# A graph layer on one core: ScalarE scales the source rows of 12 units, and another order of slots ahead of the first gather

### What is the reference?

```python
def gnn(feat, W, b, src, dst):
    degs = segment_sum(ones, dst, num_segments=N)
    norm = maximum(degs, 1.0) ** (-0.5)
    edge_in = concatenate([feat[dst], feat[src]], axis=-1)
    msg = edge_in @ W.T + b
    msg = (norm[src] * norm[dst])[:, None] * msg
    return segment_sum(msg, dst, num_segments=N)
h = maximum(layernorm(x), 0.0)     # eps 1e-5
out = x + gnn(h, W, b, src, dst)   # dst is sorted
```

### Which lines change?

The source rows of units 4 to 7, 10 to 13, 18 to 20 and 27 are scaled by ScalarE as it moves them from the bank, tile by tile, and VectorE does not scale those units; ScalarE waits for the scales first. The slots of counting, norms, statistics, checks and splits are others, the splits are listed one by one, and the norm parts are written in other groups. GpSimd's list code is the same in four functions that stand elsewhere among the centring of rows, except for the gaps between blocks, which take one wide subtraction where there were eleven narrow ones.

```diff
 @@ constants
-    SPLIT_FROM = 6
-    SPLITS_TO = [min(max(0, u - 1), max(0, (u - SPLIT_FROM) * 13 // 10)) for u in range(NU + 1)]
-    SPLITS = [list(range(SPLITS_TO[u], SPLITS_TO[u + 1])) for u in range(NU)]
-    SPLITS.append(list(range(SPLITS_TO[NU], NU + 2)))
-
-    CUT_AT = {2: 0, 8: 1, 11: 2, 14: 3}
-    HOT_AT = {3: 1, 9: 2, 12: 3}
-    COUNT_END = {1: 0, 7: 1, 10: 2, 13: 3}
-    TURN_END = {3: 0, 9: 1, 12: 2, 15: 3}
-    DEG_AT = {4: 0, 10: 1, 13: 2, 16: 3}
-    NORM_AT = {5: 0, 11: 1, 14: 2, 17: 3}
-    STATS_AT = {0: 1, 1: 2, 4: 3, 6: 4, 7: 5, 8: 6}
-    BASE_AT, CHECK_REL_AT, CHECK_AT, SUM_AT, FLAG_END = 0, 7, 14, 20, 22
+    SPLIT_AT = [6, 7, 8, 11, 13, 14, 16, 17, 17, 18, 18, 19, 19, 20, 21, 21, 22, 23, 24, 24, 24, 25, 26, 26, 27, 28, 28, 28, 28, 28]
+    SPLITS = [[e for e in range(NU + 2) if SPLIT_AT[e] == u] for u in range(NU + 1)]
+
+    DIRECT = (4, 5, 6, 7, 10, 11, 12, 13, 18, 19, 20, 27)
+    SCALED_TO = [sum(1 for e in range(u) if e not in DIRECT) for u in range(NU + 1)]
+
+    COUNT_END = {1: 0, 5: 1, 11: 2, 17: 3}
+    CUT_AT = {4: 0, 7: 1, 12: 2, 19: 3}
+    HOT_AT = {4: 1, 10: 2, 17: 3}
+    TURN_END = {4: 0, 7: 1, 13: 2, 20: 3}
+    DEG_AT = {4: 0, 8: 1, 15: 2, 20: 3}
+    NORM_AT = {6: 0, 11: 1, 18: 2, 23: 3}
+    STATS_AT = {0: (1, 2, 3), 5: (4,), 12: (5,), 14: (6,)}
+    PARTS_AT = {6: ((0, 2),), 12: ((2, 3),), 21: ((3, 4), (4, 6)), 24: ((6, 7),)}
+    BASE_AT, CHECK_REL_AT, CHECK_AT, SUM_AT, FLAG_END = 0, 1, 10, 21, 24
...
 @@ GpSimd: the same list code in four functions; the gaps in fewer operations
-            link(U.tensor_tensor(gaps[:, :, 0:GP], bases, offs[:, :, 0:GP], ALU.subtract))
-            U.memset(gaps[:, :, GP:GP + 1], FAR)
-            for q in range(GP - 1, 0, -1):
-                link(U.tensor_tensor(gaps[:, :, q:q + 1], gaps[:, :, q:q + 1], gaps[:, :, q - 1:q], ALU.subtract))
+            def block_gaps():
+                link(U.tensor_tensor(ahead[:, :, 0:GP], bases, offs[:, :, 0:GP], ALU.subtract))
+                U.tensor_copy(gaps[:, :, 0:1], ahead[:, :, 0:1])
+                U.memset(gaps[:, :, GP:GP + 1], FAR)
+                U.tensor_tensor(gaps[:, :, 1:GP], ahead[:, :, 1:GP], ahead[:, :, 0:GP - 1], ALU.subtract)
...
+            means(0)
+            centred_rows(0)
+            means(1)
             pool.wait_ge(dst_ready, 1)
             U.tensor_tensor(rel, dstT[:, :], rel, ALU.subtract).then_inc(rel_ready, 1)
+            variances(0)
             means(2)
+            centred_rows(1)
+            means(3)
             centred_rows(2)
             centred_rows(3)
             variances(1)
+            list_places()
+            means(4)
+            block_columns()
+            block_gaps()
+            centred_rows(4)
+            means(5)
             variances(2)
+            centred_rows(5)
+            nodes_of_places()
             means(6)
+            variances(3)
             centred_rows(6)
...
 @@ ScalarE
                     act.wait_ge(transformed, k + 1)
+                    if u in DIRECT:
+                        act.wait_ge(scale_ready, PASS_OF[u] // 2 + 1)
+                        moved = YZ[k % 3][:, 0:2 * n * D].rearrange("p (t k d) -> p t k d", k=2, d=D)
+                        A_.copy(zall[:, t:t + n, :], moved[:, :, 0, :])
+                        for i in range(n):
+                            last = A_.activation(xall[:, t + i, :], moved[:, i, 1, :], ACT.Copy, scale=scale[:, t + i:t + i + 1])
+                        last.then_inc(transformed_out, 1)
+                        continue
...
             def high_part(u):
                 t, n = UNITS[u]
-                act.wait_ge(h_scaled, u + 1)
+                if u in DIRECT:
+                    act.wait_ge(transformed_out, HALVES_TO[u + 1])
+                else:
+                    act.wait_ge(h_scaled, SCALED_TO[u + 1])
...
 @@ VectorE
-                    if e < NU:
+                    if e < NU and e not in DIRECT:
                         scale_rows(e)
```

More of the change, by code:

```diff
@@ L232, in gnn_layer @@
         first_i, beyond = rel.bitcast(i32), rel[:, 0:S * GP].rearrange("p (s k) -> p s k", k=GP)
-        passed = rel[:, 0:S * (GP + 1)].rearrange("p (s k) -> p s k", k=GP + 1)
+        passed, ahead = (rel[:, i * S * (GP + 1):(i + 1) * S * (GP + 1)].rearrange("p (s k) -> p s k", k=GP + 1) for i in range(2))
         AW = HI * P // 2
@@ L610, in variances, with list_places @@
                 U.tensor_tensor(var[:, s], var[:, s], dif[:, s], ALU.add).then_inc(var_ready, 1)
[L612 to L615, removed]
+            places = in_steps(rel2)[:, :, NR * GR:K]
+            bases = in_steps(base)[:, :, NR * GR:K]
+            def list_places():
+                pool.wait_ge(base_ready, 1)
+                U.tensor_tensor(rel2[:, 0:CS].rearrange("p (r k) -> p r k", k=GR), dstT[:, 0:CS].rearrange("p (r k) -> p r k", k=GR),
+                                base[:, 0:CS:GR].unsqueeze(2).broadcast_to([P, N1, GR]), ALU.subtract)
+                for i in range(NR):
+                    U.tensor_tensor(in_steps(rel2)[:, :, GR * i:GR * (i + 1)], in_steps(dstT)[:, :, GR * i:GR * (i + 1)],
+                                    in_steps(base)[:, :, GR * i:GR * i + 1].broadcast_to([P, S, GR]), ALU.subtract)
+                for c0, k in TAIL:
+                    U.tensor_tensor(rel2[:, c0:c0 + k], dstT[:, c0:c0 + k], base[:, c0:c0 + 1].broadcast_to([P, k]), ALU.subtract)
+                link(U.tensor_tensor(places, in_steps(dstT)[:, :, NR * GR:K], bases, ALU.subtract))
@@ new lines, in block_columns @@
+            def block_columns():
+                U.memset(offs[:, :, 0:1], 0.0)
+                link(U.tensor_tensor(span, span, bases, ALU.subtract))
+                for q in range(GP):
+                    link(U.tensor_tensor(offs[:, :, q + 1:q + 2], offs[:, :, q:q + 1], span[:, :, q:q + 1], ALU.add))
+                link(U.tensor_tensor(offs, offs, nodes[:, 0:GP + 1].unsqueeze(1).broadcast_to([P, S, GP + 1]), ALU.add))
+                U.tensor_copy(off_i[0:1, :].rearrange("p (s k) -> p s k", k=GP), offs[0:1, :, 0:GP])
+                pool.wait_ge(rel_checked, 1)
+                U.tensor_tensor(beyond, places, span, ALU.subtract).then_inc(places_ready, 1)
@@ new lines, in block_gaps, with nodes_of_places @@
+            def block_gaps():
[3 more added lines that the diff above has]
+                U.tensor_tensor(gaps[:, :, 1:GP], ahead[:, :, 1:GP], ahead[:, :, 0:GP - 1], ALU.subtract)
+            def nodes_of_places():
+                pool.wait_ge(outside_ready, 1)
+                link(U.tensor_scalar(passed, offs, place[:, 0:1], None, ALU.is_le))
+                link(U.tensor_tensor(passed, passed, gaps, ALU.mult))
+                U.tensor_scalar(RB[:, 0:N1], base[:, 0:CS:GR], place[:, 0:1], None, ALU.add)
+                RBs = RB[:, N1:N1 + S * (NR + 1)].rearrange("p (s i) -> p s i", i=NR + 1)
+                U.tensor_scalar(RBs[:, :, 0:NR], in_steps(base)[:, :, 0:NR * GR:GR], place[:, 0:1], None, ALU.add)
+                for i, (c0, k) in enumerate(TAIL):
+                    U.tensor_scalar(RB[:, N1 + S * (NR + 1) + i:N1 + S * (NR + 1) + i + 1], base[:, c0:c0 + 1], place[:, 0:1], None, ALU.add)
+                RBp = RBs[:, :, NR:NR + 1]
+                link(U.tensor_tensor(RBp, passed[:, :, 0:1], passed[:, :, 1:2], ALU.add))
+                for q in range(2, GP + 1):
+                    link(U.tensor_tensor(RBp, RBp, passed[:, :, q:q + 1], ALU.add))
+                U.tensor_scalar(RBp, RBp, place[:, 0:1], None, ALU.add).then_inc(lists_done, 1)
@@ L617, in _ @@
+            means(0)
+            centred_rows(0)
+            means(1)
             pool.wait_ge(dst_ready, 1)
             U.tensor_tensor(rel, dstT[:, :], rel, ALU.subtract).then_inc(rel_ready, 1)
+            variances(0)
             means(2)
+            centred_rows(1)
+            means(3)
             centred_rows(2)
-            pool.wait_ge(base_ready, 1)
-            U.tensor_tensor(rel2[:, 0:CS].rearrange("p (r k) -> p r k", k=GR), dstT[:, 0:CS].rearrange("p (r k) -> p r k", k=GR),
-                            base[:, 0:CS:GR].unsqueeze(2).broadcast_to([P, N1, GR]), ALU.subtract)
@@ L626, in _ @@
[L626 to L632, removed]
@@ L633, in _ @@
-            link(U.tensor_tensor(places, in_steps(dstT)[:, :, NR * GR:K], bases, ALU.subtract))
-            means(3)
             centred_rows(3)
             variances(1)
[L638 to L642, removed]
@@ L643, in _ @@
-            U.tensor_copy(off_i[0:1, :].rearrange("p (s k) -> p s k", k=GP), offs[0:1, :, 0:GP])
-            pool.wait_ge(rel_checked, 1)
-            U.tensor_tensor(beyond, places, span, ALU.subtract).then_inc(places_ready, 1)
-            link(U.tensor_tensor(gaps[:, :, 0:GP], bases, offs[:, :, 0:GP], ALU.subtract))
-            U.memset(gaps[:, :, GP:GP + 1], FAR)
-            for q in range(GP - 1, 0, -1):
-                link(U.tensor_tensor(gaps[:, :, q:q + 1], gaps[:, :, q:q + 1], gaps[:, :, q - 1:q], ALU.subtract))
```

(23 more changed lines are left out.)

### What did one profiled run look like?

The page is one execution under the profiler, slowest core; times in us unless marked ns, Lnnn a source line. Parts: engine busy times, 40 slices in busy tenths (PEclk is TensorE's granted clock), DMA queues, the critical chain, the costliest instruction groups (busy, mean ns, idle before and its releaser), DMA issues.

```text
span 1522.4 us, 27755 instructions
## 1 busy us (share of the span) xinstructions
PE 1377.6 (90%) x8258; PEld 816.9 (54%) x8258; DVE 915.4 (60%) x1957; ACT 858.6 (56%) x1726; POOL 1117.4 (73%) x1181
## 2 busy tenths in 40 slices
PE   6676499999999999999999999999999999999997
PEld 4555155555555555555555555555555555555554
DVE  8987755655556565656565655555565556565643
ACT  4448555555566555655665566555665556556550
POOL 5773477777777777777777777777777777777775
PEclk9869799999999999999999999999999999999999
DMA  8116733333333333333333333333333333333332
GB/s 216 48 59 180 188 85 94 93 94 89 100 90 93 90 94 94 92 92 93 95 94 93 90 99 88 95 90 98 90 93 89 95 93 94 95 92 97 89 95 77
DMA packets 119510, 149.42 MB, mean 98 GB/s; under 512 B 21964, under 2 KB 101516, under 8 KB 119166
## 3 DMA queue, kind: packets, MB, share of 16 engines
q0 software_dynamic: 50256, 104.06, 27.1%
q1 hardware_dynamic: 69104, 43.57, 10.5%
HBM read 124.99 MB, written 22.56 MB: 97 GB/s over the span
## 4 chain that ended last, share of the span: by engine, by line
PE 74%; DVE 13%; ACT 5%; issue 3%; POOL 3%; ACTq 1%; DMA 1%; POOLq 0%; DVEq 0%; SPq 0%
PE bank L1428 39%; PE bank L1419 18%; PE bank L1408 11%; PE bank L1439 5%; DVE XE L1183 3%; ACT XE L843 2%; POOL XE L682 2%; DVE XE L1178 2%; DVE HB L932 2%; DVE XE L1163 2%; DVE XE L1177 1%; DVE XE L1179 1%; ACTq L838 1%; DVE HB L921 1%; ACT XE L740 1%
## 5 line engine op out<-in xcount | busy, mean ns | idle before, releaser
L682 POOL DMA_INDIRECT XE<-table,srci x1047 | 1024.9, 979 | 359.4 <-issue 293.9
L843 ACT CAST XE<-bank 128x462 f32 (+1 forms) x1548 | 767.4, 581 | 553.3 <-PE bank L1419 552.9
L1428 PE MATMUL bank<-HB,XE 128*128 128x387 bf16 x4214 | 805.5, 327 | 1.2 <-ACT XE L843 1.2
L1428 PEld LDWEIGHTS bank<-HB,XE 128*128 128x128 bf16 x4214 | 409.1, 97 | 293.4 <-ACT XE L843 1.4
L1419 PE MATMUL bank<-XE 128*128 128x462 bf16 (+1 forms) x1548 | 401.3, 358 | 73.6 <-DVE XE L1163 67.2
L1163 DVE TENSOR_SCALAR XE<-XE,rel 128x1372 bf16<-128x1372 f16 x516 | 303.9, 603 | 247.3 <-PE bank L1419 245.7
L1419 PEld LDWEIGHTS bank<-XE 128*128 128x128 bf16 x1548 | 147.0, 97 | 236.3 <-DVE XE L1163 75.3
L1408 PE MATMUL bank<-XE 128*128 128x387 bf16 x1047 | 217.4, 328 | 3.9 <-DMA XE<-table,srci 3.9
L1177 DVE COPY XE<-bank 128x129 f32<-128x129 f32 x131 | 37.9, 289 | 294.3 <-PE bank L1408 287.4
L1148 DVE TENSOR_TENSOR XE<-bank,rel 128x1536 bf16<-128x1536 f32 x88 | 152.7, 1735 | 0.0
L1408 PEld LDWEIGHTS bank<-XE 128*128 128x128 bf16 x1047 | 101.3, 97 | 77.8 <-DMA XE<-table,srci 6.6
(11 more groups left out here) (155 smaller groups left out, 463.2 us busy)
## 6 DMA issues: line engine op xcount, KB each, us to landing
XE<-table,srci POOLq DMA_INDIRECT x1047, 2.7
XE<-in_x SPq DMA_DIRECT2D x97, 64.0 KB
XE<-own_rows SPq DMA_DIRECT2D x97, 64.0 KB
out_nodes<-XE SPq DMA_DIRECT2D x97, 64.0 KB, 1.7
table<-HB SPq DMA_DIRECT2D x4, 1358.0 KB, 13.2
XE<-in_x SPq DMA_DIRECT2D x6, 896.0 KB, 11.0
own_rows<-XE SPq DMA_DIRECT2D x5, 896.0 KB, 3.8
table<-HB SPq DMA_DIRECT2D x6, 388.0 KB, 7.4
```

What stands on the lines that cost most here:

```text
L682: pool.indirect_dma_start(G[:, n % SLOTS, :], None, table3[:, :], bass.IndirectOffsetOnAxis(ap=srci[:, c0 + j:c0 + j + 1], axis=0)).then_i ...
L843: A_.copy(A[s % 2][:, h0:h1, bass.ds(column, W14)], BUILD[i][:, 0:(h1 - h0) * W14].rearrange("p (h w) -> p h w", w=W14)).then_inc(counts_m ...
L1428: last = T.matmul(DENSE[s % 2][:, 0:3 * (D + 1)], A[s % 2][:, h, :], H3[:, h, 0:3 * (D + 1)], start=(h == 0), stop=(h == HI - 1), skip_gro ...
```

### How long did it take before?

| | us |
|---|---|
| median of 3 runs | 1524.86 |
| lowest, highest | 1522.65, 1526.35 |
| profiled execution, its own time | 1524.35 |
| its span | 1522.4 |
| busy PE, DVE, ACT, POOL | 1377.6, 915.4, 858.6, 1117.4 |
| share of PE in the chain that ended last | 74% |

### What was predicted before the run?

The prediction took TensorE to set the pace behind the first gather, so an earlier first gather was the gain: 18 us minus 4 and 2 us is 12 us, and 1524.9 - 12 = 1513 us, between 1503 and 1522.

### Faster or slower?

The edit saved 0.7% of the run time.

| | before | changed |
|---|---|---|
| median of 4 runs on the same chip | 1524.09 us | 1513.09 us |
| lowest, highest | 1522.65, 1526.35 | 1513.01, 1514.02 |
| profiled execution, its span | 1522.4 | 1511.3 |

The ratio is 0.993 with a 95% interval of 0.9918 to 0.9943: faster by 0.7%, some 11 us.

A forecast was written before the change was run, and what follows sets the result against it.

The forecast's parts named there:

- Lists near 105 us: GpSimd's node lists, ahead of the first gather: forecast done near 105 us, through less GpSimd work and an earlier check.
- 18 of 24 us: Ahead of the first gather: earlier lists give up to 24 us; DMA engines and ScalarE's queue let perhaps 18 us through.
- the late splits: Last slot ahead of the gathers: five split entries where there were three, forecast to cost 2 us.
- about 10 us of GpSimd work: GpSimd's gaps between blocks, ahead of the lists: three operations for eleven remove about 10 us.
- The late check: ScalarE's check, for which GpSimd waits 9.47 us before the lists: moved to slot 10 instead of 14.
- Scaling on ScalarE, minus 4 us: ScalarE ahead of the gathers: about 7 us of extra work over 41 tiles, of which 4 us were subtracted.
- A direct half unit: One copy and two scaled moves on ScalarE ahead of the gathers: forecast 0.92 us against 0.59 us.
- VectorE's 8 us of scalings: VectorE ahead of the gathers: loses twelve scalings, about 8 us, with no term in the final sum.
- The stall behind the norms: ScalarE awaits scales before freeing the bank, stalling TensorE: first gather 4 us later, 1529 us; slower by over 0.2%: 0.11.
- TensorE sets the pace behind the first gather: Gather stage: TensorE, with unchanged code, sets the pace, so only the first gather's start matters.
- The sum: Time to the first gather: 18 us gained, minus 4 us for ScalarE and 2 us for splits, is 12 us.

### Why was the prediction right in its number, and where its steps missed?

**The outcome and its main cause.** The kernel went from 1524.1 to 1513.1 us. The main cause is the other order of slots, by which GpSimd's node lists are done at 100.7 us instead of 129.1 us, so that moving, splitting and storing of the late units start earlier. The order and GpSimd's new list code alone, with no scaling on ScalarE, gave 1514.8 us against 1522.0 us on the same chip, and the first gather at 156.5 us instead of 169.7 us. With ScalarE's check alone put back from slot 10 to slot 14 of the changed kernel, the lists came 11.4 us later, the first gather 5.8 us later, and the time was 1518.7 us against 1522.0 us. The other 16.9 us by which the lists became earlier came without the move of the check; which of the moved tasks brought them was not taken apart. What the new order did in all shows on VectorE: it was busy for 143.3 of the first 169 us before, for 146.3 of the first 156 us with the order alone, and for 141.9 of the first 152 us in the changed kernel.

**Lists near 105 us: near.** They were done at 100.7 us. The prediction let 18 of 24 us through to the first gather and took off 2 us for the late splits, 16 us. Without the scaling on ScalarE the lists were done at 102.6 us and the first gather came 13.2 us earlier, so this part of the sum was some 3 us too high. What the late splits cost was not taken apart.

**Why they were earlier: half wrong.** The prediction had about 10 us of GpSimd work removed by three operations in place of eleven. With the eleven narrow subtractions back in the changed kernel nothing was lost: the lists were done at 100.1 us, and the time was 10.6 us below the kernel before (1511.6 against 1522.2 us on the same chip), where the changed kernel was 11.0 us below. The eleven took 4.93 us there, and a wait of GpSimd behind them shrank from 7.94 to 3.94 us. In the kernel before, ten of them took 0.3 to 0.4 us each and one took 11.55 us, beside a VectorE that ran two-byte compares and other work with hardly a break. "15.29 us in eleven operations" was read as their work; it was mostly one stall. The shortest, median and longest duration of that line (283, 287 and 11552 ns) show it. The late check, the prediction's other reason, is confirmed: 11.4 us at the lists.

**Scaling on ScalarE, minus 4 us: wrong in sign.** A direct half unit took 0.91 us on average against the 0.92 us forecast, so the price of one was right; ScalarE's busy time ahead of the gathers rose by 4.9 us (91.1 to 96.0 us), not by about 7. But VectorE's 8 us of scalings were left out of the sum, and they weigh more: with the direct scaling on top of the new order the first gather came 3.5 us earlier (156.5 to 153.0 us), and on the old order 2.5 us earlier (169.7 to 167.2 us). There the time, 1520.8 us against 1522.0 us, was not measurably different.

**The stall behind the norms: small.** The forecast's way to a slower kernel was that ScalarE waits for the scales. It waited 5.7 us in all, in two waits; no run took these waits apart.

**TensorE sets the pace behind the first gather: wrong.** This is the step that fails outright. With half of the dense matmuls left out (2064 of 327 ns) the kernel took 1520.9 us, against 1522.0 us for the kernel before and some 11 us less for the changed one, and TensorE waited 161.3 us for gathers in place of 8.1 us. With VectorE's wide compares made narrow, and all matmuls kept, it took 1487.6 us, against 1522.2 us for the kernel before on the same chip, its gathers 1.2616 us apart. What sets the end is GpSimd's issue of 1047 gathers, one after the other, 1.2889 us apart, and then some 10 us. TensorE's 91% is work that just fits beside it, with little to spare: at 1.2616 us TensorE no longer waited for any gather.

**Errors that cancelled: the number is partly luck.** The sum had 12 us at the first gather and all of it at the end. At the first gather the order brought 13.2 us where the sum had 16, and the scaling 3.5 us where it had minus 4, so 16.7 us were measured; at the last gather it was 11.3 us: 4.7 us more than the sum, then 5.4 us given back. The gather stretch was 1342.8 and 1343.2 us in the two kernels with the old order, and 1347.1, 1348.2, 1348.7 and 1348.7 us in the four kernels with the new one that leave nothing out, wherever their first gather lay between 150.7 and 158.8 us. So it is not the earlier start that costs. Of the 5.4 us, 4.2 us are the 4 ns by which each gather is longer (949 to 953 ns at the median). The median alone does not tell the stretch, though: with the direct scaling on the old order it was 946 ns, and the stretch was no shorter, as the gathers above the median took more. Where the 4 ns come from stays open.

### What carries over to other kernels?

The busiest engine need not be the one that sets the end: look for an engine whose instructions follow each other with no wait longer than its own issue gap, multiply count by mean interval, and compare with the span. Here 1047 gathers times 1.29 us is the stretch. When a group of small operations looks dear, ask for the longest one before pricing their removal, and see what the neighbouring engine did at that time. In a stage of many short dependent tasks, a check that another engine waits for is worth an early slot: four slots brought the first gather 5.8 us forward here.

### What did the runs show of the hardware?

GpSimd and VectorE hold each other up, and either can lose. In the kernel before, a GpSimd subtraction of 128x43 took 0.287 us at the median and 11.55 us once, while VectorE was busy for 15.23 of 15.40 us with compares, operations that read two tiles of SBUF and others. With the same subtractions in the new order none took over 0.383 us. There it was VectorE that lost: its 28 two-byte compares took 11.78 us instead of 5.30 us, and 13.08 us in the changed kernel, which has one wide subtraction in their place. A single compare of 0.27 us took up to 2.97 us, beside GpSimd's subtractions of 128x516. The Trainium skill, page "SBUF — State Buffer", section "Who interferes with whom", says that the two share a pair of SBUF ports under an exclusive lock and that issue order decides who blocks. Both traces agree with the lock, and no run here varied the issue order alone; but the 11.55 us outlasted any single VectorE instruction there.

A gather that GpSimd issues is lengthened by VectorE's wide compares in two-byte types and not by its one-hots of 128x1536, one input of which is read from a bank. Without the wide compares a gather took 0.955 us on average and the mean interval was 1.2616 us; with them it was 0.984 us and 1.2889 us, 28.6 us over the kernel. Beside the one-hots alone a gather took 0.956 us. The same section of the Trainium skill's page "SBUF — State Buffer" says that a compare of an input with a scalar can run in a fast mode that takes the shared pair, and that a DMA issued by GpSimd then waits to have its descriptors written. The durations agree with that; no run here shows the mode.
